# Global attention: two of sixteen maximum units of a row go through ScalarE and GpSimd, and the maxima travel by DMA

**Profile.** One profiled execution on the slowest core, in us unless ns is written; L12 is line 12 of the kernel. 1 busy time (PEld: TensorE's weight loads), 2 busy tenths in 40 slices (PEclk: granted clock), 3 DMA queues, 4 the chain that ended last, 5 costly groups with the idle time before them and its releaser, 6 DMA issues. The chain is left out here.

```text
span 2008.9 us, 48481 instructions; the slowest of 8 cores (1991.4 to 2008.9 us)
## 1 busy us (share of the span) xinstructions
PE 1698.1 (85%) x19037; PEld 968.7 (48%) x19037; DVE 1553.4 (77%) x2793; ACT 1380.7 (69%) x2168; POOL 556.3 (28%) x938
## 2 busy tenths in 40 slices
PE   3799999999999996435899759964999999989996
PEld 2122222222222222324788647753577777767775
DVE  6799999999999975895455445535889998878993
ACT  2168888888888885312566526753689998878986
POOL 3000001001000000100000130003867777667770
PEclk8589999999999997667999889987999999999998
DMA  4100000000000002002100220001010101010000
GB/s 111 55 1 1 1 25 9 1 1 33 1 1 1 1 1 44 0 0 70 27 3 3 48 63 6 2 12 55 11 37 23 37 13 47 24 36 23 3 2 8
DMA packets 58585, 42.26 MB, mean 21 GB/s; under 512 B 26652, under 2 KB 53728, under 8 KB 57592
## 3 DMA queue, kind: packets, MB, share of 16 engines
q1 hardware_dynamic: 57784, 38.38, 7.2%
q10 hardware_dynamic: 576, 0.79, 0.1%
HBM read 34.01 MB, written 5.05 MB: 19 GB/s over the span
## 5 line engine op out<-in xcount | busy, mean ns | idle before, releaser
L1107 DVE TENSOR_REDUCE fa_mxb<-fa_pM 128x1 f32<-128x512 f32 x1024 | 634.1, 682 | 23.1 <-PE fa_pM L998 15.9
L1096 ACT ACTIVATE fa_pexp<-fa_pS 128x1024 f32<-128x1024 f32 x512 | 495.4, 1021 | 84.5 <-PE fa_pS L1031 83.0
L998 PE MATMUL fa_pM<-A_kst,A_qst 51*128 51x512 bf16 x1024 | 350.7, 404 | 50.4 <-PEq L104 20.3
L1031 PE MATMUL fa_pS<-A_qst,A_kst 51*128 51x512 bf16 x1024 | 287.6, 382 | 3.7 <-ACT fa_pexp L1096 2.8
L1044 PE MATMUL fa_pO<-fa_pexp,A_vst 128*32 128x512 f32 x2048 | 274.4, 607 | 0.1
L2422 POOL TENSOR_TENSOR D_qc<-D_qc,D_qs 128x256 f32<-128x256 f32 x256 | 209.4, 843 | 60.4 <-DVE D_qs L2307 55.5
L998 PEld LDWEIGHTS fa_pM<-A_kst,A_qst 51*128 51x128 bf16 x1024 | 81.3, 94 | 244.5 <-DVE fa_mxb L1107 191.3
L1031 PEld LDWEIGHTS fa_pS<-A_qst,A_kst 51*128 51x128 bf16 x1024 | 75.9, 95 | 206.3 <-ACT fa_pexp L1096 171.9
L955 POOL CAST fa_mpart<-fa_mx 128x4 bf16<-128x4 f32 x64 | 12.3, 193 | 569.1 <-DVE fa_mx L1111 569.1
L2008 PE MATMUL D_pj<-D_wqk,D_xs 128*128 128x512 f32 x256 | 141.2, 637 | 8.4 <-DVE D_xs L2295 5.9
L2474 POOL TENSOR_TENSOR D_qn<-D_qc,D_rc 128x512 f32<-128x512 f32 x128 | 130.4, 1050 | 7.0 <-issue 7.0
(11 more groups left out here) (302 smaller groups left out, 3246.4 us busy)
## 6 DMA issues: line engine op xcount, KB each, us to landing
D_wqk<-L_ffn_Wqkv SPq DMA_DIRECT2D x6, 1024.0 KB, 4.8
D_wv<-L_ffn_Wqkv SPq DMA_DIRECT2D x6, 512.0 KB, 6.9
D_wo<-L_ffn_Wo SPq DMA_DIRECT2D x6, 512.0 KB, 4.2
D_w<-L_ffn_W SPq DMA_DIRECT2D x6, 341.0 KB
q_parts<-sp_parts SPq DMA_DIRECT2D x4, 384.0 KB, 2.8
k_parts<-sp_parts SPq DMA_DIRECT2D x12, 128.0 KB, 2.7
A_qst<-q_parts SPq DMA_DIRECT2D x24, 64.0 KB
A_kst<-k_parts SPq DMA_DIRECT2D x12, 128.0 KB
```

The lines of the kernel that those rows point to most:

```text
L998: nc.tensor.matmul(bank(use), qst[rows, gi % 2, j // 2, q0:q0 + P], kst[rows, gi % 2, j // 2, kb * 512:(kb + 1) * 512], start=True, stop=T ...
L1031: last = nc.tensor.matmul(pS[:, 2 * hp + r, :], kst[rows, par, hp, kt * P:(kt + 1) * P], qst[rows, par, hp, q0:q0 + QC], start=True, stop= ...
L1096: nc.scalar.activation(pe_[:, kt % 2, 2 * hp:2 * hp + 2, :], pS[:, pair(hp), :], ACT.Exp, scale=float(HD0) ** -0.5).then_inc(e_sb, 1)
L1107: nc.vector.tensor_reduce(mxb[:, qt, j, kb:kb + 1], bank(use), AX.X, ALU.max).then_inc(max_sb, 1)
```

**Starting point.**

| what | value |
|---|---|
| time, median of 3 runs | 2032.53 us (2026.72 to 2115.79) |
| profiled execution | 2010.7 us, its span 2008.9 us |
| spans of the eight cores | 1991.4 to 2008.9 us |
| busy over the span | PE 85%, DVE 77%, ACT 69%, POOL 28% |
| 200 to 600 us (attention): L1107, reductions of units on DVE | 380.8 us busy, x614 |
| 100 to 700 us: granted TensorE clock | 0.91 in the first 100 us, 1.00 after |
| 700 to 760 us | DVE 44.74, ACT 53.58, PE 54.86 us busy |

**Reference program.**

```python
x = L0_attn_x                                     # (2, 2048, 128)
x = x + _L0_attn_ref(_layernorm(x), w_qkv, w_proj, b_proj)
x = x + _L0_ffn_ref(...)                          # FP4 linear layers
x = x + _L1_attn_ref(...)                         # attention in windows of 32 and across them
x = x + _L1_ffn_ref(...)                          # six layers of local attention and GLU

def _L0_attn_ref(x, w_qkv, w_proj, b_proj):
    qkv = einsum('bnc,cd->bnd', x, w_qkv).reshape(b, n, 3, 16, 8).transpose(2, 0, 3, 1, 4)
    q, k, v = qkv[0] * 8 ** -0.5, qkv[1], qkv[2]
    attn = softmax(einsum('bhnd,bhmd->bhnm', q, k), axis=-1)
    out = einsum('bhnm,bhmd->bhnd', attn, v)
    return out.transpose(0, 2, 1, 3).reshape(b, n, c) @ w_proj + b_proj
```

**Patch.** Of the 16 units of a row of 128 queries, the first of head 0 and the first of head 1 no longer go to VectorE. TensorE writes this pair into one of the two PSUM bank pairs that the scores use, ScalarE copies it to SBUF, and GpSimd folds 512 columns to 256 and to 128 by the sum of one half and the positive part of the difference, clamped so that it stays finite. VectorE reduces the 2 x 128 columns left when it closes the row. The three-part maxima are padded to 32 columns and turned by a VectorE transpose, stored to DRAM and loaded into the stacked queries by DMA; the turn on TensorE and the casts on ScalarE are gone. The order of TensorE's work within four key tiles is written out as a list (S: score product, M: unit of head parity 0 or 1, V: the four heads' value products, E: a pair); units are 14 to a row, and the loads of later head groups are spread over four rows.

```diff
-    NU = HPG * NQT * NKB
+    NROW = STEPS * NQT
+    PER_ROW = HPG * NKB - 2
...
+    ORDER = ("S00 S01 M0 S10 S11 M0 V M0 E M1 M1",
+             "S00 M1 S01 S10 S11 M0 V M1",
+             "S00 S01 M1 M0 S10 S11 V",
+             "S00 S01 M0 M1 M0 S10 S11 V M1")
...
+        pair_out, excess = k.sb("pair", [P, 2, 512]), k.sb("excess", [P, 2, 256])
+        pair_max = k.sb("pair_max", [P, 2, 2, FOLDED])
...
+        LEAD, PAIR_LEAD, PAIR_AT, TURN_LAG, OUT_KT = 20, 6, 4, 4, 1
+        order = [o.split() for o in ORDER]
+        halves = [int(tok[1]) for o in order for tok in o if tok[0] == "M"]
+        assert len(halves) == PER_ROW and halves.count(0) == PER_ROW // 2
+        def of_row(s):
+            left = {r: [(2 * jj + r, kb) for jj in range(HPG // 2) for kb in range(NKB) if (jj, kb) != (0, 0)]
+                    for r in range(2)}
+            return [(s,) + left[halves[(i - LEAD) % PER_ROW]].pop(0) for i in range(PER_ROW)]
+        units = [u for s in range(NROW) for u in of_row(s)]
+        ordinal = {u: i for i, u in enumerate(units)}
+        program = []
+        done = 0
+        def put_unit():
+            nonlocal done
+            if done < len(units):
+                program.append(("unit",) + units[done])
+                done += 1
+        def put_pair(s):
+            if s < NROW:
+                program.append(("pair", s))
+        put_pair(0)
+        while done < NQT * PER_ROW + LEAD:
+            if done % PER_ROW == PAIR_AT and done // PER_ROW + 1 < PAIR_LEAD:
+                put_pair(done // PER_ROW + 1)
+            put_unit()
         for n in range(STEPS):
             for kt in range(KT):
+                for tok in order[kt % 4]:
+                    if tok[0] == "S":
+                        program.append(("score", n, kt, int(tok[1]), int(tok[2])))
+                    elif tok[0] == "V" and (n or kt):
+                        program.append(("times_v",) + ((n, kt - 1) if kt else (n - 1, KT - 1)))
+                    elif tok == "E":
+                        put_pair(n * NQT + kt // 4 + PAIR_LEAD)
+                    elif tok[0] == "M":
+                        put_unit()
                 if kt == OUT_KT and n:
+                    program.append(("output", n - 1))
+        program += [("times_v", STEPS - 1, KT - 1), ("output", STEPS - 1)]
...
+            def rows(s):
+                n, qt = divmod(s, NQT)
+                sp.wait_ge(turned, s + 1)
+                sp.dma_start(scratch["rows"][s], mT[:, qt, :]).then_inc(m_out, 16)
+                sp.wait_ge(m_out, 16 * (s + 1))
+                parts = scratch["rows"][s].rearrange("(g c) q -> c g q", g=4)
+                q0 = n % NQ * QC + qt * P
+                for r in range(2):
+                    for jj in range(HPG // 2):
+                        c = (2 * jj + r) * NPART
+                        sp.dma_start(qst[max_rows(r), n // NQ % 2, jj, q0:q0 + P].rearrange("c (g q) -> c g q", g=4),
+                                     parts[c:c + NPART]).then_inc(m_row[s % (2 * NQT)], 16)
...
+            def split(s):
+                qt = s % NQT
+                pool.wait_ge(max_done, s + 1)
+                pool.wait_ge(turned, max(s + 1 - NQT, 0))
                 high, rest = mx[:, qt, :], mr[:, qt, :]
+                parts = mpart[:, qt, 0:HPG * NPART].rearrange("p (j i) -> p j i", i=NPART)
                 for i in range(NPART):
+                    last = nc.gpsimd.tensor_copy(parts[:, :, i], high)
                     if i + 1 < NPART:
                         pool.drain()
+                        nc.gpsimd.tensor_tensor(out=rest, in0=high, in1=parts[:, :, i], op=ALU.subtract)
                         pool.drain()
                         high = rest
                 last.then_inc(m_split, 1)
+            def fold(s):
+                pool.wait_ge(pair_done, place["pair", s] + 1)
+                for half, to in ((256, pair_out[:, :, 0:256]), (FOLDED, pair_max[:, s % 2, :, :])):
+                    one, other, over = pair_out[:, :, 0:half], pair_out[:, :, half:2 * half], excess[:, :, 0:half]
+                    nc.gpsimd.tensor_tensor(out=over, in0=other, in1=one, op=ALU.subtract)
+                    pool.drain()
+                    nc.gpsimd.tensor_scalar(over, over, 3e38, 0.0, ALU.min, ALU.max)
+                    pool.drain()
+                    last = nc.gpsimd.tensor_tensor(out=to, in0=one, in1=over, op=ALU.add)
+                    if half > FOLDED:
+                        pool.drain()
+                last.then_inc(folded, 1)
...
+            fold(0)
+            for s in range(NROW):
+                split(s)
+                if s + 1 < NROW:
+                    fold(s + 1)
...
-            def max_row(use):
-                _, n, qt = use
-                pe.wait_ge(m_split, n * NQT + qt + 1)
-                bank_free(use)
-                for j in range(HPG):
-                    last = nc.tensor.matmul(bank(use)[max_rows(j), j // 2 * P:(j // 2 + 1) * P], mpart[:, qt, j, :],
-                                            const["identb"][:, :], start=True, stop=True)
-                last.then_inc(m_ps, 1)
+                product(bank(use), *use[1:]).then_inc(max_ps, 1)
+            def pair_free(i):
+                pe.wait_ge(pair_done, max(i - 1, 0))
+            def max_pair(use):
+                i = place[use]
+                pair_free(i)
+                for j in (1, 0):
+                    last = product(pS[:, 2 * (i % 2) + j, :], use[1], j, 0)
+                last.then_inc(pair_ps, 1)
...
+            def score(use):
+                _, n, kt, hp, r = use
                 par, q0 = n // NQ % 2, n % NQ * QC
+                i = place["exp", n, kt, hp]
+                if (kt, hp, r) == (0, 0, 0):
+                    for qt in range(NQT):
+                        pe.wait_ge(m_row[n % 2 * NQT + qt], 16 * HPG * (n // 2 + 1))
+                if r == 0:
+                    pair_free(i)
+                rows = stack(r)
+                last = nc.tensor.matmul(pS[:, 2 * (i % 2) + r, :], kst[rows, par, hp, kt * P:(kt + 1) * P],
+                                        qst[rows, par, hp, q0:q0 + QC], start=True, stop=True)
+                if r == 1:
+                    last.then_inc(pair_ps, 1)
+            def times_v(use):
+                _, n, kt = use
+                if kt == 0:
                     pe.wait_ge(v_in, n // NQ + 1)
                     pe.wait_ge(o_sb, n)
+                for hp in range(2):
+                    pe.wait_ge(pair_done, place["exp", n, kt, hp] + 1)
+                    for j in (2 * hp, 2 * hp + 1):
+                        last = nc.tensor.matmul(pO[32 * j:32 * j + 32, :], vst[:, n // NQ % 2, kt, j, :],
+                                                pe_[:, kt % 2, j, :], start=(kt == 0), stop=(kt == KT - 1))
+                last.then_inc(pv_done, 1)
+            step = {"unit": max_unit, "pair": max_pair, "output": turn_output, "score": score, "times_v": times_v}
+            for use in program:
+                step[use[0]](use)
...
+            def copy_pair(i, s):
+                act.wait_ge(pair_ps, i + 1)
+                act.wait_ge(folded, s)
+                nc.scalar.copy(pair_out[:, :, :], pS[:, pair_banks(i), :]).then_inc(pair_done, 1)
+            def exps(i, n, kt, hp):
+                act.wait_ge(pair_ps, i + 1)
+                act.wait_ge(pv_done, max(n * KT + (kt - 1), 0))
+                nc.scalar.activation(pe_[:, kt % 2, 2 * hp:2 * hp + 2, :], pS[:, pair_banks(i), :],
+                                     ACT.Exp, scale=float(HD0) ** -0.5).then_inc(pair_done, 1)
...
-                if (j, kb) == LAST_OF_QT:
+                if i % PER_ROW == PER_ROW - 1:
                     dve.drain()
-                    dve.wait_ge(m_split, max(n * NQT + qt + 1 - NQT, 0))
+                    dve.wait_ge(folded, s + 1)
+                    nc.vector.tensor_reduce(mxb[:, qt, 0:2, 0], pair_max[:, s % 2, :, :], AX.X, ALU.max)
+                    dve.drain()
+                    dve.wait_ge(m_split, max(s + 1 - NQT, 0))
                     nc.vector.tensor_reduce(mx[:, qt, :], mxb[:, qt, :, :], AX.X, ALU.max).then_inc(max_done, 1)
+                if i % PER_ROW == TURN_LAG - 1 and s:
+                    turn(s - 1)
+            def turn(s):
+                dve.wait_ge(m_split, s + 1)
+                dve.wait_ge(m_out, 16 * max(s + 1 - NQT, 0))
+                nc.vector.transpose(mT[:, s % NQT, :], mpart[:, s % NQT, :]).then_inc(turned, 1)
...
```

More of the change, by code:

```diff
@@ L787, in _ @@
                 load(c)
-            others = [(const["identb"][:, :], const["identb_d"])] + moves["others"]
+            others = moves["others"]
             for to, src in others:
@@ L827, in full_attention_pass @@
     STEPS = NGRP * NQ
-    NU = HPG * NQT * NKB
+    NROW = STEPS * NQT
+    PER_ROW = HPG * NKB - 2
+    FOLDED = 128
     K = len(PAIRS) * HD0 + NPART
+    ORDER = ("S00 S01 M0 S10 S11 M0 V M0 E M1 M1",
+             "S00 M1 S01 S10 S11 M0 V M1",
```

(188 more changed lines are left out.)

5 lines of the change are left out of this document (removed).

**Effect.** The changed kernel takes 2143.23 us in the median of four executions (2125.15 to 2169.57) against 2030.8 us before. The change makes the kernel slower by about 92 us (0.0454 x 2031; the interval is 77 to 107 us).

The account below looks back on a forecast made before the run. The prediction took a once-per-row loop through ScalarE's copy and GpSimd's fold as the bound: 11.8 us against 10.4, over some 58 rows +80 us on 2032, lead-in and tail about cancelling against one row fewer; forecast 2110 us, range 2050 to 2150.

Parts of the forecast that it names:

- closed loop: Global attention stage, once per row: copy, scores, products, closing, split and fold wait on each other, 11.8 us against 10.4 before.
- The rival: From the experiments: TensorE's new order starves VectorE whatever GpSimd does; two-buffer kernel at 2100 us or more; no chance given.
- copy: ScalarE's copy of the score pair from PSUM, waiting for the fold of the pair before: 1.05 us of the loop.
- scores, unit, products, to the last reduction: TensorE behind the copy: second score pair, a unit, value products of 1.06 us and the row's last unit, 2.1 us together.
- last reduction and the closing of the row: VectorE at the row's end: the last unit's reduction and the two closing ones with drains, 1.4 us.
- split: Work ahead of GpSimd's fold, able to start only once the row's maximum is closed: 1.5 us.
- fold: GpSimd's six dependent operations on the copied pair, with 0.7 us of drains, sized from its nearest rows: 5.6 us.
- semaphores: Signalling between engines around the loop: 0.15 us per row.
- 58 rows at 1.4 us more each: Global attention rows: the loop's 11.8 us against 10.4 us over some 58 rows adds 80 us to 2032.
- What VectorE would have allowed: Global attention row by VectorE alone: two reductions fewer, one small reduction, a transpose and a drain more, 9.7 us.
- the case in which GpSimd folds fast enough: Strongest other way: GpSimd folds in under 3.5 us, VectorE paces at 9.7 us per row, near 1990 us; chance of faster 0.08.
- the maxima carried by DMA cost nothing: Maxima taken to the stacked queries by DMA have over a row of lead, so they add no time.

**Why the prediction was right.**

The prediction said 2110 us, in a range of 2050 to 2150 us, slower by over 2% with a chance of 0.75. The two fastest executions took 2125 and 2127 us.

**The main cause.** GpSimd folds the copied pair in one SBUF buffer, so ScalarE may not copy the next pair until the fold of the one before is done. ScalarE works in order, and TensorE's second score pair of the next key tile needs the banks that the copy frees. Behind that pair stand the value products and the last unit of the row, behind the last unit the closing of the row, and behind the closing GpSimd's split and its next fold. That is a closed loop over four engines, once per row of 128 queries. Once it has closed, behind the first six rows, a row takes 12.46 us where it took 10.45 us before, with VectorE as the pace. The number that shows it: with a second buffer for the pair, and nothing else changed, the mean over all 63 rows went from 12.26 to 10.08 us and the kernel from 4.5% slower than before to 1.3% faster. The rival, that the new order of TensorE's work starves VectorE by itself, is ruled out by the same run, which keeps that order. In the two profiled executions 57 rows at 2.01 us more each make up the whole 114.4 us between the spans of one core (1995.2 and 2109.6 us); the timed executions are about 92 us apart. The profiled execution of the kernel before, at 2010.7 us, was faster than all its timed ones, and why is open.

**Was the loop right, term by term?** The prediction had 11.8 us. One turn of the loop in the trace, from one copy of the pair to the next, has 12.94 us, and the 32 turns between 200 and 600 us of that core have 12.50 us in the mean:

| term | predicted, us | one turn of the trace, us | mean of 32 turns, us |
|---|---|---|---|
| copy | 1.05 | 1.01 | 1.01 |
| scores, unit, products, to the last reduction | 2.1 | 3.07 | 2.55 |
| last reduction and the closing of the row | 1.4 | 1.44 | 1.45 |
| split | 1.5 | 1.50 | 1.53 |
| fold | 5.6 | 5.76 | 5.77 |
| semaphores | 0.15 | 0.16 | 0.20 |

The fold was sized well from GpSimd passes of other stages: two-operand passes over 512 and 256 columns took 1.28 and 0.73 us, the clamps 0.61 and 0.40 us. From 256 to 512 columns that is 2.15 ns for each further column of two operands ((1.277 - 0.727) / 256). The Trainium skill, "GPSIMD Engine Reference", section 3.1, gives about 2.6 cycles for an element of a two-input operation, which at its 1.2 GHz makes an estimate of 2.2 ns; the trace agrees, with 2.15 ns.

**The step that was mis-sized** is the second term. It was put together from products at full clock, 1.06 us, and at full clock it holds: in eleven of the 32 turns it is 2.0 us, with a granted clock of 1.00. But while the loop waits for GpSimd, TensorE stands idle, for 2.2 us in the one turn of the table, and the granted clock behind that was 0.63 and 0.54; the eight product matmuls took 1.90 us, which is 0.84 of the 0.97 us missing in that turn. In 20 of the 32 turns the clock of this stretch lay between 0.52 and 0.86 and the term between 2.2 and 3.6 us. The mean, 2.55 us, is 0.45 of the 0.70 us by which the loop is longer than predicted. Over 200 to 600 us the granted clock was 0.90, against 1.00 before and 1.00 again with the second buffer. So the low clock is an effect of the loop that lengthens the loop, and no cause of its own. The Trainium skill, "TensorE: Matmul & The Clock Gate", Part 1, has the array's default as the half rate, which activity releases; the trace shows the fall behind the idle stretch.

**How near the number came is in part luck.** The prediction counted 58 rows at 1.4 us more each, about 80 us. The number of rows fits, as the first six of the 63 rows take no longer than before, but each of the others takes 2.0 us more: by the traces the sum was short by nearly a third, 80 against 114 us. The timed executions are 92 us apart, so the forecast looks closer than its sum was.

**Is the loop really additive?** Yes, at two places. Without the two clamping passes, 1.3 us of fold with their drains, the row lost 1.71 us and the kernel came within 0.5% of the one before. The fold gave 1.33 us of that, and the stretch with the products, now at a granted clock of 0.99, about 0.45. With the value products issued ahead of the waiting score pair instead of behind it, the row lost 1.12 us and the kernel was 2.2% slower than before instead of 4.5%.

**What VectorE would have allowed** was put at 9.7 us per row: 10.4 less two reductions (1.24), plus one over 2 x 128 columns (0.35) and a transpose with its drain (0.25), which makes 9.76. The kernel with two buffers showed 10.08 us. The reduction over 2 x 128 columns takes 0.42 us and not 0.35, and 0.44 us per row stay as waits of VectorE ahead of its reductions, which the prediction left out. So even with the loop cut the change is worth 1.3%, about 27 us, and not the 40 us of the case in which GpSimd folds fast enough, which the prediction put near 1990 us. The 1992.39 us of the kernel with two buffers is near that number by chance: its runs stand beside 2018 us for the kernel before and not 2031 us.

**That the maxima carried by DMA cost nothing** fits the run with two buffers: the granted clock and TensorE's busy time stay up (96 of 100 us), and no wait for those transfers shows among the larger ones. It was not tried by itself, and neither was the order of TensorE's work alone; what each adds to the 1.3% stays open.

**What to carry to other kernels.**

Before work is moved to an engine that seems idle, follow the buffer that it uses: if the next fill waits for it, and what stands behind that fill in program order leads back to the same engine, the times around that loop add up, and their sum is the pace, however idle each engine looks (GpSimd was busy for only 48 of 100 us). Such a loop is cut by one more buffer, or shortened by putting independent work ahead of the instruction that waits; both can be read from the order of waits before anything is built. When the kernel is built, look at the waits that end an engine's idle time and follow them until they close.

**What the runs showed of the hardware.**

Idle stretches of up to 2.2 us on TensorE, coming back once a row of 12.5 us, brought the granted clock of 400 us from 1.00 to 0.90, with product matmuls at 1.90 us instead of 1.06 us right behind some of them. Not every such stretch is followed by a fall: in 10 of the 30 rows that had one, the clock was still at 1.00 from the end of the copy to the start of the row's last reduction, and in the other 20 it lay between 0.52 and 0.86. Nor does the fall come at a fixed distance: behind one idle stretch of 1.96 us the first products still took 1.20 us, and the granted clock was 0.82 in the 2.5 us around them and 0.50 in the 4.4 us after that, in which TensorE was busy throughout. The less TensorE idled ahead of the waiting score pair, the less clock was lost, over the same 400 us:

| kernel | idle there, us in total and times | granted clock |
|---|---|---|
| changed kernel | 51.0, 30 | 0.90 |
| with the value products ahead | 23.8, 29 | 0.97 |
| without the clamping passes | 18.2, 28 | 0.99 |
| with two buffers | 2.6, 9 | 1.00 |

The prediction had left the clock out.
